# Value products of an attention kernel: two key blocks issued together in every second iteration, with four buffers of probabilities

## The edit

The value products of blocks i - 2 and i - 1 are issued together after the scores of each even block i, eight products in a row, and none after those of odd blocks. The last two blocks of a pair are weighed after the scores of block 0 of the next pair. As the probabilities of three blocks are now alive at once, `probs` has four buffers in place of two.

```diff
+PSETS = 4
...
-        probs = sb("probs", [P, 2, 2 * GROUP, 512])
+        probs = sb("probs", [P, PSETS, 2 * GROUP, 512])
...
-                            act.activation(probs[:, i % 2, q, :], t_b[(4 * i + q) % 3][:, :], ACT.Exp,
+                            act.activation(probs[:, i % PSETS, q, :], t_b[(4 * i + q) % 3][:, :], ACT.Exp,
                                            scale=SM_SCALE).then_inc(p_ready, 1)
...
-                    m = mm(pv_b[VPAD * q:VPAD * q + VPAD, :], v9[:, par, i, :], probs[:, i % 2, q, :],
+                    m = mm(pv_b[VPAD * q:VPAD * q + VPAD, :], v9[:, par, i, :], probs[:, i % PSETS, q, :],
                            start=(i == 0), stop=(i == TILES - 1))
...
-                        if i > 0:
+                        if i % 2 == 0 and i > 0:
+                            weigh_values(J, u % 2, i - 2)
                             weigh_values(J, u % 2, i - 1)
-                        elif not (first and u == 0):
+                        elif i == 0 and not (first and u == 0):
+                            weigh_values(J - 1, (u - 1) % 2, TILES - 2)
                             weigh_values(J - 1, (u - 1) % 2, TILES - 1)
...
             attention_loop(pe, pairs)
+            weigh_values(PAIRS - 1, 1, TILES - 2)
             weigh_values(PAIRS - 1, 1, TILES - 1)
```

## The program it belongs to

```python
q4 = q.reshape(B, S, QH, D_HEAD)
k4 = jnp.repeat(k.reshape(B, S, N_HEAD, D_HEAD), N_QUERY, axis=2)
v4 = jnp.repeat(v.reshape(B, S, N_HEAD, D_HEAD), N_QUERY, axis=2)
scores = jnp.einsum('bsnd,btnd->bnst', q4, k4) * scale
probs = jax.nn.softmax(scores, axis=-1)
a_dot = jnp.einsum('bnst,btnd->bsnd', probs, v4)
...
out = (a_dot * (1.0 - w) + a_mem * w).reshape(B, S, D_MODEL)
```

## Baseline

| what | before |
|---|---|
| median of 3 runs | 980.62 us (979.93 to 981.55) |
| the profiled execution | span 978.9 us |
| TensorE busy | 953.3 us (97%) |
| VectorE busy | 794.0 us (81%) |
| ScalarE busy | 660.0 us (67%) |
| chain that ended last, by engine | PE 90%, ACT 4%, DVE 4% |
| chain, by line | L943 26%, L931 24%, L899 22% |
| granted TensorE clock, 200 to 800 us | 1.00 |

### Its profile

One profiled execution on the slowest core, in us unless ns is written; L12 is line 12 of the kernel. 1 busy time (PEld: TensorE's weight loads), 2 busy tenths in 40 slices (PEclk: granted clock), 3 DMA queues, 4 the chain that ended last, 5 costly groups with the idle time before them and its releaser, 6 DMA issues.

```text
span 978.9 us, 18148 instructions
## 1 busy us (share of the span) xinstructions
PE 953.3 (97%) x5212; PEld 361.5 (37%) x5212; DVE 794.0 (81%) x1493; ACT 660.0 (67%) x1363; POOL 159.9 (16%) x496
## 2 busy tenths in 40 slices
PE   6999989999999999999999999999999999998998
PEld 4666643333333333333333333333333333232565
DVE  5788799888888888888888888888888888871565
ACT  3565534777777777777777777777777777778442
POOL 7243320111111111111111111111111112111130
PEclk8999987999999999999999999999999999999999
DMA  3213220000000000000000000000000000000011
GB/s 95 68 47 109 68 66 20 19 20 20 20 20 20 20 19 19 19 20 24 22 23 22 19 19 19 19 19 19 19 19 19 19 19 20 1 2 1 22 32 33
DMA packets 28661, 26.78 MB, mean 27 GB/s; under 512 B 4048, under 2 KB 21712, under 8 KB 28624
## 3 DMA queue, kind: packets, MB, share of 16 engines
q1 hardware_dynamic: 27936, 25.73, 8.5%
q10 hardware_dynamic: 688, 0.59, 0.2%
HBM read 19.10 MB, written 6.82 MB: 26 GB/s over the span
## 4 chain that ended last, share of the span: by engine, by line
PE 90%; ACT 4%; DVE 4%; issue 1%; POOL 1%; DMA 0%; ACTq 0%; DVEq 0%
PE bank L943 26%; PE bank L931 24%; PE bank L899 22%; PE bank L850 4%; PE bank L839 3%; PE bank L840 3%; PE bank L963 2%; DVE mx L738 2%; ACT x_hat L497 1%; ACT probs L595 1%; PE bank L828 1%; PE bank L875 1%; PE bank L864 1%; PE bank L952 1%; PE bank L867 1%
## 5 line engine op out<-in xcount | busy, mean ns | idle before, releaser
L738 DVE TENSOR_REDUCE mx<-bank 128x1 f32<-128x512 f32 x1024 | 635.3, 683 | 96.8 <-PE bank L899 92.9
L595 ACT ACTIVATE probs<-bank 128x512 f32<-128x512 f32 x1024 | 535.0, 602 | 178.7 <-PE bank L931 178.5
L899 PE MATMUL bank<-k_op,q_op 96*128 96x512 bf16 x1024 | 393.7, 387 | 3.5 <-DVE mx L738 3.5
L931 PE MATMUL bank<-q_op,k_op 99*128 99x512 bf16 x1024 | 387.4, 382 | 3.4 <-ACT probs L595 3.4
L943 PE MATMUL bank<-probs,v 128*32 128x512 f32 x2048 | 272.7, 605 | 0.1
L931 PEld LDWEIGHTS bank<-q_op,k_op 99*128 99x128 bf16 x1024 | 99.2, 98 | 266.4 <-ACT probs L595 162.2
L899 PEld LDWEIGHTS bank<-k_op,q_op 96*128 96x128 bf16 x1024 | 100.3, 98 | 117.5 <-DVE mx L738 55.5
L651 DVE SCALAR_TENSOR_TENSOR gated<-th,bank 128x512 f32<-128x512 f32 x48 | 34.9, 728 | 51.4 <-ACT th L523 51.1
L943 PEld LDWEIGHTS bank<-probs,v 128*32 128x32 f32 x2048 | 40.3, 108 | 91.5 <-ACT probs L595 89.0
L523 ACT ACTIVATE th<-bank 128x512 f32<-128x512 f32 x48 | 28.6, 595 | 47.3 <-PE bank L840 47.1
L430 POOL TENSOR_TENSOR r_mix<-r_sum,omw 128x16 f32<-128x16 f32 x32 | 7.1, 223 | 300.3 <-DVE r_sum L768 300.3
(11 more groups left out here) (90 smaller groups left out, 485.1 us busy)
## 6 DMA issues: line engine op xcount, KB each, us to landing
q_op<-q_spill SPq DMA_DIRECT2D x64, 144.0 KB
k_op<-k_spill SPq DMA_DIRECT2D x96, 48.0 KB
q_spill<-q_p SPq DMA_DIRECT2D x8, 384.0 KB, 2.9
x_n<-x SPq DMA_DIRECT2D x8, 256.0 KB, 2.9
x_r<-x SPq DMA_DIRECT2D x8, 256.0 KB, 3.3
out<-out_c SPq DMA_DIRECT2D x8, 256.0 KB, 2.3
k_spill<-k_p SPq DMA_DIRECT2D x8, 192.0 KB, 3.2
q_op<-m_rows SPq DMA_DIRECT2D x32, 12.0 KB
```

The costliest lines, as they stand in the source:

```text
L595: act.activation(probs[:, i % 2, q, :], t_b[(4 * i + q) % 3][:, :], ACT.Exp, scale=SM_SCALE).then_inc(p_ready, 1)
L738: dve.tensor_reduce(mx[:, par, q // 2, st, q % 2:q % 2 + 1], a_b[n % 3][:, :], AX.X, ALU.max).then_inc(a_used, 1)
L899: mm(a_b[idx % 3][:, :], q_op[0:MAXROW, slot, g, P * st:P * st + P], k_op[0:MAXROW, slot, 512 * half:512 * half + 512], start=True, stop=T ...
L931: mm(t_b[idx % 3][:, :], k_op[0:MAXROW + PARTS, u, P * i:P * i + P], q_op[0:MAXROW + PARTS, u, g, 512 * half:512 * half + 512], start=True ...
```

## Forecast, written ahead of the run

TensorE was taken to bound the attention, VectorE close behind. A double step of 6.24 us in place of 5.70 made a pair 1.7 us longer, about 30 pairs 51 us: 1031 us, 8 times in 10 between 1010 and 1046.

## Timing with the edit

Change in run time: +1.7%.

The changed kernel takes 996.79 us (median of 4 runs, 996.18 to 998.62), the kernel before 980.38 us beside it: a ratio of 1.0166, with a 95% interval from 1.0154 to 1.0178. It is slower by 16 us, 1.7%. The forecast of 1031 us had the direction, but three times the size, and its range does not hold the time.

What follows compares the result with a forecast made beforehand.

Steps and rivals of the forecast that it cites:

- TensorE bounds the kernel before, VectorE close behind: In the attention, a step costs TensorE 2.85 us; VectorE's four reductions take 2.48 us, so it idles under 0.4 us.
- The eighth maxima product of a double step waits for the fifth reduction: Reusing VectorE's first bank, it starts near 3.9 us in place of 3.26, so TensorE stalls 0.65 us.
- 0.2 us for semaphore and weight load behind a reduction: Time from the fifth reduction's end, at 3.7 us, to the start of the eighth maxima product, near 3.9 us.
- One switch from value products to scores less saves 0.10 us: On TensorE, the work stays the same but one switch fewer in two steps makes them 5.59 us, unstalled.
- The sum: A double step takes 6.24 us against 5.70, a pair 1.7 us more, about 30 pairs 51 us more: 1031 us.
- The transposes hide in the stall: Each pair's transposes, four of L963 and one more, now stand inside double steps and hide in TensorE's 0.65 us stall.
- The last pair gains some tenths: About 30 of 32 pairs have maxima products beside them; the last pair was to gain some tenths of a us.
- The strongest way to the other side: VectorE frees banks early, sixteen products run unstalled, 128 double steps save 0.10 us each: 968 us; chance of faster 0.06.

## Review

### Why the prediction was right in its direction and wrong in its size

The main cause of the slowdown is the stall of TensorE on VectorE's three banks, each of which holds a maxima product until VectorE has reduced it. Grouping the value products of two blocks puts sixteen score and maxima products in a row in front of them; the sixteen and their sixteen value products are called a double step here. TensorE makes a maxima product every 0.44 us, and VectorE reads a bank in 0.60 us. So the banks fill, and TensorE loses 0.50 us in each double step of 5.96 us; then the value products keep it for 1.85 us, and VectorE idles 0.87 to 1.09 us. With reductions of half the length the stall was gone: a double step took 5.46 us, and the changed kernel took 959.5 us, where the kernel before with the same cut took 973.9 us. With all the work kept, and the maxima product put ahead of the score product, the changed kernel took 981.3 us beside 981.8 us of the kernel before.

Point by point:

- **TensorE bounds the kernel before, VectorE close behind.** Right. With reductions of half the length the kernel before gained only 2.7 of the 725.1 us that 31 pairs take.
- **The eighth maxima product of a double step waits for the fifth reduction, as it reuses that bank.** Right. It started 3.79 us behind the first score; 3.9 was forecast.
- **0.2 us for semaphore and weight load behind a reduction.** Too much, and this is the first of the two terms that were mis-sized. Reductions in a row start 0.60 us apart and the last lasts 0.68, so the fifth of a run that began at 507.81 ended at 507.81 + 4 times 0.60 + 0.68 = 510.89, and the product started at 510.96, 0.07 us later. The trace of the kernel before had it: a run of reductions began at 503.88 us, so its first ended at 503.88 + 0.68 = 504.56, and the weight load that waited for it started at 504.62. The forecast had a stall of 0.65 us, and it was 0.50.
- **One switch from value products to scores less saves 0.10 us.** Also mis-sized, the second term. That was only the longer first product behind the value products. A group has a cost of its own as well: eight value products took 0.99 us and sixteen 1.85, so a second group costs 0.13 us more. Unstalled, a double step took 5.46 us, not 5.59.
- **The sum.** The two errors have the same sign: 6.24 us forecast against 5.96 measured, 0.28 us too much. Times four double steps and 30 pairs that is 34 us, as much as from 1031 to 997 us. That it fits so closely is in part luck: the 31 pairs grew by 14.0 us where 51 were forecast, 37 less, and the stretch behind them took back 2.9. The forecast was a small difference of large numbers, 6.24 less 5.70, and an error of 5% in the first halves that difference. The range allowed for 21 us less, 0.17 us in each of 120 double steps, and the two terms together were 0.28 us too large.
- **The transposes hide in the stall.** Right. In the changed kernel a double step with the transpose of the maxima took the usual 5.96 us, and with half reductions that transpose came out again, 5.72 against 5.46 us.
- **The last pair gains some tenths.** Wrong, though small. Behind the last of the maxima's transposes the span was 2.9 us longer. There two steps take 5.21 us (value products at 908.36 and 913.57 us) in place of 2 times 2.40: without maxima products ScalarE's three banks fill in the same manner. With exponentials of half the length the two steps took 4.18 us, and the stretch 96.7 us in place of 101.6.
- **The strongest way to the other side**, that the banks come free in time and 128 double steps gain 0.10 us each, did not come about with whole reductions. With reductions of half the length it did, and gave 14.4 us against the kernel before with the same cut.

Four buffers alone, without the grouping, took 982.1 us beside 982.1 us, so the buffers have no part in it. Exponentials of half the length changed the 31 pairs from 739.1 to 738.0 us, 1.1 us, so ScalarE has next to none in the loop either.

What one product and one reduction cost can be set beside a page. The Trainium skill, VectorE: DVE Perf Modes, in its section on the TRN2 errata, gives a matmul 6 cycles more than its columns at 2.4 GHz and a VectorE operation out of PSUM 120 cycles more than its elements at 0.96 GHz. For 512 columns that is an estimate of 216 ns, and the trace agrees with 0.22 us between products. For the reduction the estimate is 658 ns: a reduction alone took 0.68 us, but in a row they started 0.60 us apart, and it is this measured distance that sets the pace of the banks.

### What to carry to other kernels

Before work of one engine is grouped, ask what the engines that it feeds live on meanwhile, and what happens in the stretch that becomes denser. Here the loop through the banks gives both kernels. VectorE's part of a step runs from its first reduction over the one that the last maxima product waits for (0.68 us for the first to end, 0.60 more for each further one), 0.07 us of hand-over, the pause from the last maxima product ahead of the value products to the first behind them, and 0.42 us from a product's start to its reduction. Before the change the pause was 0.22 + 0.99 + 0.32 = 1.53 us, and the last of four products waited for the first reduction: 0.68 + 0.07 + 1.53 + 0.42 = 2.70 us, less than the 2.85 us of TensorE's own work, so nothing stalled. After it the last of eight waits for the fifth, and the pause is 510.96 to 513.36, 2.40 us: 0.68 + 4 times 0.60 + 0.07 + 2.40 + 0.42 = 5.97 us, more than TensorE's own 5.46, and 5.96 us is what a double step took. Where two engines are as close as these, 2.48 us of reductions in a step of 2.85, forecast the cycle by the loop through the banks, not by sums of busy time, and take the small terms, hand-over and the cost of a group, from rows of their own, as the result is the difference of two numbers that are almost the same.

### What the runs showed that was not expected

- A group of eight float32 value products, each on its own 32 columns of weights, costs 0.99 us and sixteen cost 1.85: 0.11 us for each further one, and 0.13 us for the group. With the next product's 0.32 in place of 0.22 us, a group costs 0.23 us beyond its products.
- A weight load that waits on a reduction starts 0.07 us behind its end by this profile, and the product with it, 510.95 and 510.96 us. While that load waits, the score product behind it waits too: the load of a maxima product started at 510.35 us, and the score product behind it only at 510.58, though the exponential that had its bank was done at about 510.3, by the spacing of the six in that run. The Trainium skill, TensorE: Matmul & The Clock Gate, in its step-by-step section, has matmuls stay in program order while weight loads alone are pulled ahead, and the trace agrees.
- The rotation of three banks over 32 products starts again at each pair, so that its first products wait for a later reader than all others. Nothing of this is to be seen in the kernel before. In the changed kernel a score product waited there too, at 515.28 us, inside the stall on VectorE; with reductions of half the length it costs 0.35 us a pair.
- The order of two products that go together, 0.22 us apart, moved the kernel from 996.8 to 981.3 us.
